# Alibi attention: scores once, by query, and probabilities turned on TensorE

## The edit

The scores by key, the turned maxima and their DMAs, the mask matmuls and the denominators are gone. The work goes by tiles of 128 queries (128 of them). VectorE writes the biased, negated scores with their minimum to SBUF; ScalarE takes the exponential in place and adds it up along the way; VectorE takes the reciprocal; GpSimd multiplies the probabilities by it; TensorE turns them four tiles later into a ring of three PSUM buffers shared with the scores; VectorE (three tiles) or ScalarE (the widest) copies them to SBUF, and six tiles after the scores the value product runs over 128 queries at a time. The remaining pieces are spread, one use of the proj bank to a tile.

```diff
+    NT = NU * KT
+    TURN, VALUES = 4, 6
+    Q, K, V, OUT = -5, -4, 1, 10
     slope = [float((2 ** -0.5) ** (h + 1)) for h in range(2 * PAIRS)]
     half = (slice(0, HD), slice(HD, P))
     first_col = [P * (qt * (qt + 1) // 2) for qt in range(KT)]
-
-    def unit(n):
-
-        return (n, n // B, n % B) if 0 <= n < NU else None
+    slots = range(-10, NT + 9)
...
+        ring = pb("ring", [P, 3, 2, T], F32)
...
+                if at := tile(j - 1):
+                    m, n, qt = at
+                    w = (qt + 1) * P
+                    pool.wait_ge(s["recip"].sem, s["recip"].at(m + 1))
+                    for h in range(2):
+                        nc.gpsimd.tensor_scalar(probs[:, n % 2, qt, h, 0:w], probs[:, n % 2, qt, h, 0:w],
+                                                recip[:, m % 4, h:h + 1], None, ALU.mult
+                                                ).then_inc(s["weighted"].sem, 1)
...
+                if at := tile(j - 1):
+                    m, n, qt = at
+                    w = (qt + 1) * P
+                    if m >= 4:
+                        act.wait_ge(s["recip"].sem, s["recip"].at(m - 3))
+                    for h in range(2):
+                        act.wait_ge(s["max"].sem, s["max"].at(2 * m + h + 1))
+                        p = probs[:, n % 2, qt, h, 0:w]
+                        nc.scalar.activation(p, p, ACT.Exp, bias=low[:, m % 4, h:h + 1], scale=-1.0,
+                                             accum_out=sums[:, m % 4, h:h + 1]).then_inc(s["exp"].sem, 1)
+                if (at := tile(j - TURN)) and evacuated(at[0])[0] == "turn_act":
+                    m, n, qt = at
+                    w = (qt + 1) * P
+                    if m >= 4:
+                        act.wait_ge(s["pv"].sem, s["pv"].at(m - 3))
+                    act.wait_ge(s["turned"].sem, s["turned"].at(m + 1))
+                    nc.scalar.activation(turned[:, m % 4, :, 0:w], ring[:, place["turned", m] % 3, :, 0:w], ACT.Copy
+                                         ).then_inc(s["turn_act"].sem, 1)
...
+                if at := tile(j):
+                    m, n, qt = at
+                    w, col = (qt + 1) * P, first_col[qt]
+                    if m >= 4:
+                        dve.wait_ge(s["exp"].sem, s["exp"].at(2 * (m - 3)))
+                    if m >= 8:
+                        dve.wait_ge(s["turned"].sem, s["turned"].at(m - 7))
+                    for h in range(2):
+                        dve.wait_ge(s["scores"].sem, s["scores"].at(2 * m + h + 1))
+                        nc.vector.tensor_tensor_reduce(
+                            probs[:, n % 2, qt, h, 0:w], ring[:, place["scores", m] % 3, h, 0:w], base[:, col:col + w],
+                            scale=-slope[2 * (n // B) + h], scalar=3e38, op0=ALU.add, op1=ALU.min,
+                            accum_out=low[:, m % 4, h:h + 1]).then_inc(s["max"].sem, 1)
+                if (at := tile(j - TURN)) and evacuated(at[0])[0] == "turn_dve":
+                    m, n, qt = at
+                    w = (qt + 1) * P
+                    if m >= 4:
+                        dve.wait_ge(s["pv"].sem, s["pv"].at(m - 3))
+                    dve.wait_ge(s["turned"].sem, s["turned"].at(m + 1))
+                    nc.vector.tensor_copy(turned[:, m % 4, :, 0:w], ring[:, place["turned", m] % 3, :, 0:w]
+                                          ).then_inc(s["turn_dve"].sem, 1)
+                if at := tile(j - 1):
+                    m, n, qt = at
+                    if m >= 4:
+                        dve.wait_ge(s["weighted"].sem, s["weighted"].at(2 * (m - 3)))
+                    dve.wait_ge(s["exp"].sem, s["exp"].at(2 * (m + 1)))
+                    nc.vector.reciprocal(recip[:, m % 4], sums[:, m % 4]).then_inc(s["recip"].sem, 1)
...
+            def ring_bank(kind, m):
+
+                at = place[kind, m]
+                if at >= 3:
+                    was, m = uses[at - 3]
+                    name, count = ("max", 2 * (m + 1)) if was == "scores" else evacuated(m)
+                    pe.wait_ge(s[name].sem, s[name].at(count))
+                return ring[:, at % 3]
...
             def output(at):
                 n, pair, b = at
-                pe.wait_ge(s["divide"].sem, s["divide"].at(n + 1))
+                if n == 0:
+                    pe.wait_ge(s["feat"].sem, s["feat"].at(16))
+                pe.wait_ge(s["raw"].sem, s["raw"].at(n + 1))
                 proj_bank(("added", n + 1))
                 nc.tensor.matmul(pj[:], wo[:, pair], o_sb[:, n % 2], start=True, stop=True).then_inc(s["out"].sem, 1)
 
-            def scores(at, qt):
-                n, pair, b = at
+            def scores(at):
+                m, n, qt = at
+                b = n % B
                 if qt == 0:
                     pe.wait_ge(s["lo"].sem, s["lo"].at(2 * n + 2))
-                if n or qt:
-                    pe.wait_ge(s["max"].sem, s["max"].at(8 * n + 2 * qt))
-                tile, w = slice(qt * P, (qt + 1) * P), (qt + 1) * P
+                out = ring_bank("scores", m)
+                rows, w = slice(qt * P, (qt + 1) * P), (qt + 1) * P
                 for i, (q, k) in enumerate(((qh, kh), (qh, kl), (ql, kh))):
                     for h in range(2):
-                        mm = nc.tensor.matmul(sc_ps[:, h, 0:w], q[half[h], b, tile], k[half[h], b, 0:w],
+                        mm = nc.tensor.matmul(out[:, h, 0:w], q[half[h], b, rows], k[half[h], b, 0:w],
                                               start=i == 0, stop=i == 2)
                         if i == 2:
                             mm.then_inc(s["scores"].sem, 1)
 
-            def scores_t(at, kt):
-                n, pair, b = at
-                if kt == 0:
-                    pe.wait_ge(s[f"rows{n % 2}"].sem, s[f"rows{n % 2}"].at(64 * (n // 2 + 1)))
-                if n or kt:
-                    pe.wait_ge(s["exp"].sem, s["exp"].at(8 * n + 2 * kt))
-                tile, right = slice(kt * P, (kt + 1) * P), slice(kt * P, T)
-                for i, (k, q) in enumerate(((kh, qh), (kh, ql), (kl, qh))):
-                    for h in range(2):
-                        nc.tensor.matmul(st_ps[:, h, right], k[half[h], b, tile], q[half[h], b, right],
-                                         start=i == 0, stop=False)
+            def turn(at):
+                m, n, qt = at
+                pe.wait_ge(s["weighted"].sem, s["weighted"].at(2 * (m + 1)))
+                out = ring_bank("turned", m)
                 for h in range(2):
-                    nc.tensor.matmul(st_ps[:, h, right], minus[half[h]], mrows[half[h], n % 2, right],
-                                     start=False, stop=False)
-                for i, w in enumerate((HD, P)):
-                    for h in range(2):
-                        mm = nc.tensor.matmul(st_ps[:, h, kt * P:kt * P + w], mask[half[h], 2 * i],
-                                              mask[half[h], 2 * i + 1, 0:w], start=False, stop=i == 1)
-                        if i == 1:
-                            mm.then_inc(s["st"].sem, 1)
-
-            def values(at, kt):
-                n, pair, b = at
-                if kt == 0:
+                    for kt in range(qt + 1):
+                        keys = slice(kt * P, (kt + 1) * P)
+                        mm = nc.tensor.transpose(out[:, h, keys], probs[:, n % 2, qt, h, keys], g.identity)
+                mm.then_inc(s["turned"].sem, 1)
+
+            def values(at):
+                m, n, qt = at
+                b = n % B
+                if qt == 0:
                     pe.wait_ge(s["vg"].sem, s["vg"].at(n + 1))
                     if n:
                         pe.wait_ge(s["raw"].sem, s["raw"].at(n))
-                pe.wait_ge(s["exp"].sem, s["exp"].at(8 * n + 2 * kt + 2))
-                for h in range(2):
-                    mm = nc.tensor.matmul(o_ps[half[h], kt * P:T], v[:, b, kt, half[h]],
-                                          probs[:, n % 2, h, kt, kt * P:T], start=kt == 0, stop=kt == KT - 1)
-                if kt == KT - 1:
-                    mm.then_inc(s["pv"].sem, 1)
-
-            def denominators(at):
-                n, pair, b = at
-                pe.wait_ge(s["summed"].sem, s["summed"].at(3 * n + 3))
-                if n:
-                    pe.wait_ge(s["log"].sem, s["log"].at(n))
-                for h in range(2):
-                    nc.tensor.matmul(den_ps[half[h], 0:P], g.ones_64, probs[:, n % 2, h, 0, 0:P], start=True, stop=True)
-                for h in range(2):
-                    mm = nc.tensor.matmul(den_ps[half[h], P:T], g.ones_64, sums[:, n % 2, h], start=True, stop=True)
-                mm.then_inc(s["den"].sem, 1)
-
-            def max_rows(at):
-                n, pair, b = at
-                pe.wait_ge(s["max"].sem, s["max"].at(8 * (n + 1)))
-                if n:
-                    pe.wait_ge(s["max_split"].sem, s["max_split"].at(n))
```

(214 more changed lines are left out.)

53 lines of the change are left out of this document (7 added, 46 removed).

## The program it belongs to

```python
q, k, v = jnp.split(x @ w_qkv, 3, axis=-1)        # to_heads: (b, 16, 512, 64)
sim = jnp.einsum('bhid,bhjd->bhij', q * SCALE, k)
sim = sim - abs(j - i) * slopes[h]                # slopes: 2 ** (-(h + 1) / 2)
sim = jnp.where(causal, mask_value, sim)
attn = jax.nn.softmax(sim, axis=-1)
out = jnp.einsum('bhij,bhjd->bhid', attn, v)
return out.transpose(0, 2, 1, 3).reshape(b, n, 1024) @ w_out + b_out
```

## Baseline

| | |
|---|---|
| time, median of 3 runs | 1987.11 us (1986.58 to 1989.87) |
| the profiled execution | 1983.38 us, span 1981.6 us |
| mean granted TensorE clock | 0.933 |
| busy: PE, DVE, ACT, POOL | 1757.4, 1302.6, 1170.8, 342.3 us |
| the Alibi stage | about 545 to 978 us |
| ACT q_hi L1620, mean of one | 688 ns |
| DVE q_lo L1701, mean of one | 752 ns |
| ACT exponential L1594, 128x512 | 685 ns |
| DVE maxima L1665, 128x512 | 689 ns |
| DVE divide L1709, 128x512 | 2147 ns |

### Profiler output for the unedited kernel

How to read it: one execution, slowest core, us unless ns; L and a number is a source line. 1 busy time by engine, 2 the same in 40 slices (tenths; PEclk the granted TensorE clock), 3 DMA queues, 4 the chain that set the end, 5 groups by cost and what they waited for, 6 DMA issues and landing times. The chain is left out here.

```text
span 1981.6 us, 31443 instructions
## 1 busy us (share of the span) xinstructions
PE 1757.4 (89%) x9938; PEld 1003.3 (51%) x9938; DVE 1302.6 (66%) x2237; ACT 1170.8 (59%) x2095; POOL 342.3 (17%) x348
## 2 busy tenths in 40 slices
PE   5699978999599999999899987999999868987997
PEld 3233346787265565565378843333333324744786
DVE  2688834776356565565368868888888734625687
ACT  3377766887255555555555543777777855244554
POOL 1000003222032332332223330000000000000233
PEclk8699988999699999999989986999999988987899
DMA  2511011210100000000032104000000000000221
GB/s 107 162 40 36 18 33 45 96 64 22 46 5 2 4 5 5 5 2 2 1 106 88 72 14 146 19 19 20 17 17 17 10 0 1 1 0 24 104 87 42
DMA packets 43414, 74.42 MB, mean 38 GB/s; under 512 B 9052, under 2 KB 25108, under 8 KB 39700
## 3 DMA queue, kind: packets, MB, share of 16 engines
q1 hardware_dynamic: 43308, 73.06, 11.3%
HBM read 58.13 MB, written 13.85 MB: 36 GB/s over the span
## 5 line engine op out<-in xcount | busy, mean ns | idle before, releaser
L602 ACT ACTIVATE probs<-scoresT 128x512 f32<-128x512 f32 x768 | 416.7, 595 | 164.4 <-PE scoresT L700 157.0
L627 DVE TENSOR_REDUCE neg_max<-scores 128x2 f32<-128x1024 f32 x384 | 459.7, 1223 | 81.6 <-PE scores L688 80.2
L1133 PE MATMUL up_ps<-h_parts,w_up_parts 128*128 128x512 f32 x1200 | 304.1, 404 | 7.2 <-DVE hidden L1264 4.9
L1133 PEld LDWEIGHTS up_ps<-h_parts,w_up_parts 128*128 128x128 f32 x1200 | 232.9, 195 | 62.8 <-DVE hidden L1264 6.7
L700 PE MATMUL scoresT<-q_stack,k_stack 64*128 64x512 f32 x768 | 194.4, 503 | 39.5 <-ACT probs L602 38.6
L1275 DVE TENSOR_TENSOR hidden_parts<-hidden,hidden_parts 128x512 fp32r<-128x512 f32 x232 | 161.9, 717 | 75.9 <-ACT hidden_parts L1190 68.7
L1141 PE MATMUL down_ps<-hidden_parts,w_down_parts 128*128 128x512 f32 x792 | 205.1, 401 | 3.4 <-DVE hidden_parts L1275 3.3
L711 PE MATMUL values<-probs,v_group 128*32 128x512 f32 x1536 | 206.3, 609 | 0.4 <-ACT probs L602 0.4
L700 PEld LDWEIGHTS scoresT<-q_stack,k_stack 64*128 64x128 f32 x768 | 72.8, 186 | 255.3 <-ACT probs L602 237.0
L688 PE MATMUL scores<-k_stack,q_stack 62*128 62x512 f32 x768 | 167.4, 453 | 34.3 <-DVE neg_max L627 14.3
L1665 DVE CUSTOM_DVE_ANT_0 biased<-scores,alibi 128x128 bf16<-128x128 f32 (+3 forms) x256 | 114.8, 485 | 116.6 <-PE scores L1770 116.6
(11 more groups left out here) (256 smaller groups left out, 2461.9 us busy)
## 6 DMA issues: line engine op xcount, KB each, us to landing
weights_of<-scratch_comb SPq DMA_DIRECT2D x25, 1024.0 KB, 4.7
q_stack<-scratch_q SPq DMA_DIRECT2D x32, 96.0 KB
k_stack<-scratch_k SPq DMA_DIRECT2D x32, 96.0 KB
scratch_q<-hi SPq DMA_DIRECT2D x12, 256.0 KB, 2.8
scratch_k<-hi SPq DMA_DIRECT2D x12, 256.0 KB, 3.3
q_stack<-max_parts SPq DMA_DIRECT2D x192, 4.0 KB
q_stack<-scratch_q SPq DMA_DIRECT2D x64, 48.0 KB
k_stack<-scratch_k SPq DMA_DIRECT2D x64, 48.0 KB
```

Source lines behind the costliest of these rows:

```text
L602: nc.scalar.activation(probs[:, kt, j], st_ps[:, (TILES * gp + t) % ST_BANKS], ACT.Exp, scale=scale).then_inc(s["exp"].sem, 1)
L627: nc.vector.tensor_reduce(neg_max[:, gp % 2].rearrange("p (h c) -> p h c", h=2)[:, :, u], sc_ps[:, ring_slot(p, name)], X, ALU.max, negate ...
L1133: mm = nc.tensor.matmul(up_ps[:, n % 4], wup[:, q, w_part, k, t * P:(t + 1) * P], hp[:, h_part, cols(c)], start=w_part + h_part == 0, stop ...
```

## Timing with the edit

Run time went down by 3.1%.

| | before | after |
|---|---|---|
| time, median | 1987.71 us (1986.58 to 1989.87, 4 runs) | 1925.52 us (1922.3 to 1930.83, 4 runs) |
| span of the profiled execution | 1981.6 us | 1922.4 us |
| mean granted TensorE clock | 0.933 | 0.936 |
| busy: PE, DVE, ACT, POOL | 1757.4, 1302.6, 1170.8, 342.3 us | 1695.4, 1297.3, 1181.0, 491.6 us |

The change makes the kernel faster: ratio 0.9688, 95% interval 0.9664 to 0.9713, 62 us. The forecast was 1956 us with a range of 1934 to 1984: right in direction, with half of the gain, and outside the range.

The account below looks back on a forecast made before the run. TensorE was taken to bound the Alibi stage: 4.4 us a unit removed, transposes and narrower value products added, 45 us saved over 32 units, less a 13 to 25 us stall, about 30 us gain: 1956 us, range 1934 to 1984.

Parts of the forecast that it names:

- The main cause: Alibi stage: TensorE bounds it, busy 100 of 100 us; its own work falls by 1.4 us a unit, 45 us over 32.
- The scores by key: TensorE, per unit: removing their blocks, from 0.57 to 1.43 us with the turned maxima, takes off about 3.4 us.
- the denominators' matmuls: TensorE, per unit: removed; given half of the 703.48 to 705.50 stretch shared with the output projection, 1.0 us.
- The price of a transpose: TensorE, per unit: 20 added 128x128 transposes at some 0.14 us each, 2.8 us, from four together taking 0.66 us.
- The narrow value products: TensorE, per unit: 10 narrow blocks where there were 4 wide ones, 0.2 us more allowed.
- The stall in front of K's projection: Single projection bank: K waits for ScalarE and VectorE to take Q; 0.4 to 0.8 us a unit, 13 to 25 us.
- TensorE's own work: Alibi stage, per unit: falls by 1.4 us to 12.1 us, worth 45 us over 32 units.
- The 30: Whole kernel: about 30 us of gain remains after the stall gives back part of the 45 us.
- The feared case: Relay runs in lockstep with TensorE, GpSimd slowing VectorE: 13.9 us a unit, 2000 us; chance of slower 0.11.
- none binds: Per unit, VectorE about 8.5 us, ScalarE 9.5, GpSimd below 8: none binds by itself.

## Review

### Why the prediction was right in direction and too low by half

**The main cause, as predicted: TensorE bounds the stage in both kernels, and the change takes work off it.** The scores by key (their four blocks and the turned maxima 3.5 us a unit, where 3.4 had been put) and the denominators' matmuls (1.0 us) went; turning and narrower value products came. A unit fell from 13.52 to 12.07 us, 46 us in 32 units. That this is work and not waits was shown from both sides. With two of the three passes of the scores by key left out of the kernel before, and all its waits left in, it took 41.7 us less, for 40 us of matmuls. With every transpose of the kernel after issued twice, it took 60 us more, and a unit grew by 1.93 us for 2.15 us of transposes.

**The price of a transpose was the term that was mis-sized.** The prediction knew only that four transposes together last 0.66 us, tail of the last included. That is 0.165 us each, and it put 0.14, so it took off too little for the tail. In the kernel after, blocks of 2 and of 8 last 0.44 and 1.09 us: 0.11 us for each one more, and 0.22 us of tail, which off 0.66 leaves 0.11 each. The doubled transposes measured 0.107 us (16 in 1.72 us), with 0.28 us as the duration of one. Twenty cost 2.1 to 2.3 us a unit and not 2.8, so 16 to 22 us less over the stage. Eight of them start 0.106 us apart, and their weight loads fill the time without a gap (0.86 us for eight). The Trainium skill, "TensorE: Matmul & The Clock Gate", section "LDWEIGHTS (loading the stationary operand)", has a load take its columns divided by 1.2 in ns, by columns and not by rows; for 128 columns that is an estimate of 107 ns, and the trace agrees. So the load of the probabilities, and not the passage of the identity, seems to set the distance; no run varied the one without the other.

**The narrow value products were sized nearly right.** The four blocks of 4, 8, 12 and 16 matmuls take 0.37, 0.59, 0.81 and 1.02 us, 2.8 us against about 2.5 before; 0.2 us had been allowed for the 0.3. Twelve more matmuls are 0.65 us, 0.054 us each. By the same section, a load of their 64 columns is an estimate of 53 ns, and the trace agrees.

**The stall in front of K's projection came as forecast.** 0.4 to 0.8 us a unit were predicted. The last two transposes ahead of it start at 706.65 us and cost some 0.25 (an estimate from 0.107 us each), the projection starts at 707.48: a stall of about 0.6 us, 0.40 of it idle TensorE. TensorE's own work is then 11.5 us a unit: the prediction had 12.1. When K's projection was put behind the value products, most of the stall went to V's projection, and the kernel took 1930.1 us, no less. This fits the cause that was forecast, one projection bank that three projections and the output pass through in turn; that a second bank would end the stall was not shown.

**The ends of the stage were left out of the sum.** The prediction counted 32 units and nothing else. Filling and draining fell from 24.6 to 14.9 us: the first exponential came 28.3 us after the first projection, behind three units projected and two scored, and now comes 11.8 us after it, with two projected and the first tile scored. TensorE's granted clock stays at the lower of its two levels for 17 us of the stage, where it was 25. The way to the first projection fell by 2 us. With one more unit projected ahead, the kernel took 1930.5 us, its stage 4.5 us more, and the lower clock lasted 24 us, which supports this; it is the weakest result by the timed runs, as its interval just overlaps that of the kernel after. Together these 12 us and the 16 us too few for 32 units (46 and not 30) make 28 of the 30.5 us by which 1956 missed 1925.5. The 30 was already the friendly end of the sum: 45 us of work less 13 to 25 us of stall are 20 to 32, with 26 in the middle, so by their middle the 32 units were 20 us too low, about what the transposes were overpriced by.

**The feared case did not come.** It was that the relay of maxima, exponential, reciprocal, GpSimd's multiply and copy would run in lockstep with TensorE, with VectorE slowed by GpSimd, at 2000 us. With GpSimd's multiply cut to 128 keys, its busy time fell from 71 to 40 us in 100 and the kernel took 1926.9 us, the same. GpSimd came to 8.7 us a unit of 12.07, where below 8 had been put, VectorE to 7.8 and ScalarE to 7.6, where it had been 8.5 and 9.5; as forecast, none binds. VectorE was not slowed: its 512-column pass over the scores took 689 ns before and after. What had been slow was the division. These rows are of the kernel before, the first two from the steady part, the third from the drain:

```profile
710.54 1.83 POOL L1577 TENSOR_TENSOR prob_sums<-probs 128x768 f32<-128x768 f32 x1 [3.23 <-ACT probs L1594]
...
710.66 2.26 DVE L1709 TENSOR_TENSOR out_pair<-out_pair,recip 128x512 f32<-128x512 f32 x1
...
969.57 0.69 DVE L1709 TENSOR_TENSOR out_pair<-out_pair,recip 128x512 f32<-128x512 f32 x1
```

In 27 of 32 units it began just behind GpSimd's widest sum, as here by 0.12 us, and took 2.26 us (once 2.10), ending some 0.55 us after that sum. The last five, of which four ran with GpSimd idle and one began 0.04 us ahead of the sum, took 0.69 us, and in that one case the sum took 2.34 us and not 1.83. The Trainium skill, "SBUF — State Buffer", section "SBUF: two separate sides", says that a VectorE instruction with two SBUF inputs and a GpSimd one that reads SBUF lock each other out, and whichever starts first goes first. The trace agrees: the division had two, and the maxima and copies that remain have one input in PSUM or one alone. TensorE waited for it once, 1.4 us in the drain, so its end is not where the gain came from: with the division left in and matmuls taken out, the kernel before gained their 40 us in full.

### What to carry to other kernels

Where an engine is busy 100 of 100 us, sum what a change takes from it and adds to it by the distances of starts in a long block of the same instruction, or by the difference of two blocks of different length. Do not divide one short block, with the tail in it or guessed off: here this overpriced a transpose by a third. Then add the ends of the pipeline to the sum: units that must be projected or scored ahead of the first result were paid here at the lower clock (0.50 granted) and with every wait in the open. An engine that went from 30 to 71 us of 100, but whose results were wanted only three tiles later by the bounding one, cost nothing here.

### What was not expected of the hardware

- Twenty to forty transposes a unit did not lower TensorE's clock: it was granted 1.00 in every stretch of 100 us from 600 to 900 us, with the transposes once and twice. The Trainium skill, "TensorE: Matmul & The Clock Gate", section "Part 4: PE-mode transpose", has the full clock not engage for transposes. Mixed with matmuls, as here, the clock stayed full even with 16 of them in a row (1.72 us); no run here has transposes alone.
- GpSimd's multiply by one value for each partition takes longer than its sum of two tensors. The means of the steady part of the kernel after are in this group of rows (line, engine, operation, shapes, count, busy us, mean ns, idle before); a sum over 512 columns took 1274 ns in the kernel before. It was far from mattering here.

```profile
L1564 POOL TENSOR_SCALAR probs<-probs,recip 128x512 f32<-128x512 f32 x56 | 86.8, 1562 | 10.4 <-DVE recip L1680 10.4
...
L1564 POOL TENSOR_SCALAR probs<-probs,recip 128x128 f32<-128x128 f32 x56 | 33.1, 603 | 0.3 <-DVE recip L1680 0.2
```
